# A degree histogram with two one-hot columns per matmul, edges loaded first, and a bias row added by an accumulating DMA

## The diff under test

The edges are the first load on SP's queue. A chunk holds 24 edges per partition (432 columns with padding of -1), and one matmul takes two of its columns: 98 weight columns against 128 moving columns, so that two of the four 49x64 blocks of the result are counts, which are summed later; there are 216 matmuls. DVE's statistics of x stand between the one-hot writes, and its check that edges are sorted stands behind them. SP fills `base_d` with the bias row, and POOL sends the scaled x onto it with an accumulating DMA in place of its own addition. The table has 14 buffers (seven of them in G) in place of seven slots, and ACT's and DVE's splitting of the attention weights stands behind the table.

```diff
-EP, EC = 125, 425
-CH = 25
-NCH = EC // CH
+EP, EC, ECP = 125, 425, 432
+CH = 24
+NCH = ECP // CH
...
+        def pair_buf(n):
+            if n < TB_SLOTS:
+                return tb16[:, n, :, :, :]
+            i = 2 * (n - TB_SLOTS)
+            return G[:P, i // US, i % US:i % US + 2, :].rearrange("p m (h d) -> p m h d", h=2)
...
 # SP
+            sp.dma_start(edg[:, :, :], e3).then_inc(S["edges_in"], 16)
             for i in range(4):
                 sp.dma_start(x_all[:, 7 * i:7 * i + 7, :], xv[:, 7 * i:7 * i + 7, :]).then_inc(S[f"x_in{i}"], 16)
-                if i == 1:
-                    sp.dma_start(edg[:, :, :], e3).then_inc(S["edges_in"], 16)
-                    sp.dma_start(T["nxt"][0:EP - 1, :], e3[1:EP, 0, :]).then_inc(S["nxt_in"], 16)
+            sp.dma_start(T["nxt"][0:EP - 1, :], e3[1:EP, 0, :]).then_inc(S["nxt_in"], 16)
...
+            sp.wait_ge(S["consts"], CONSTS)
+            for i in range(4):
+                sp.dma_start(base_d.rearrange("(t p) d -> p t d", p=P)[:, 7 * i:7 * i + 7, :],
+                             bc_out(T["brow"][:, :], 7)).then_inc(S["base_init"], 16)
+
             sp.wait_ge(S["cnt_sb"], 1)
-            sp.dma_start(cnt_d.rearrange("(a b) -> a b", b=CB), T["cnt_ab"][:, :]).then_inc(S["cnt_out"], 16)
-            sp.wait_ge(S["cnt_out"], 16)
-            sp.dma_start(T["cnt_t"][:, :], cnt_d.rearrange("(t p) -> t p", p=P)).then_inc(S["cnt_in"], 16)
+            for r in range(2):
+                sp.dma_start(cnt_d[r, :].rearrange("(a b) -> a b", b=CB),
+                             T["cnt_ab"][r:2 * CA:2, CB * r:CB * r + CB]).then_inc(S["cnt_out"], 16)
+            sp.wait_ge(S["cnt_out"], 32)
+            sp.dma_start(T["cnt_t"][:, :, :], cnt_d.rearrange("r (t p) -> t r p", p=P)).then_inc(S["cnt_in"], 16)
...
 # POOL
                 pool.wait_ge(S["base_mul"], 7 * i + 7)
-                q = x_all[:, 7 * i:7 * i + 7, :]
-                link(pool.tensor_tensor(q, q, bc_out(T["brow"][:, :], 7), ALU.add))
-                pool.dma_start(bv[:, 7 * i:7 * i + 7, :], q).then_inc(S["base_out"], 16)
+                pool.wait_ge(S["base_init"], 64)
+                pool.dma_start(bv[:, 7 * i:7 * i + 7, :], x_all[:, 7 * i:7 * i + 7, :], accum_op=ALU.add)\
+                    .then_inc(S["base_out"], 16)
...
 # ACT: deg_sqrt and the 14 table_high pairs now stand ahead of the four weight-splitting activations (wrest_hi)
...
 # DVE
-            row_stats(0)
-            row_stats(1)
-            row_scales(0)
-
             dve.wait_ge(S["edges_in"], 16)
-            dve.wait_ge(S["nxt_in"], 16)
             dst = edg[:, :, 1]
             dve.tensor_scalar(ab_i[:, 0, :], dst, 6, None, ALU.logical_shift_right)
             link(dve.tensor_scalar(ab_i[:, 1, :], dst, 63, None, ALU.bitwise_and))
-            dve.tensor_copy(ab_f[:, :, :], ab_i[:, :, :])
-            link(dve.memset(viol[:, :], 0.0))
-            row_stats(2)
-            row_scales(1)
-            row_stats(3)
+            dve.memset(ab_f[:, :, EC:ECP], -1.0)
+            link(dve.tensor_copy(ab_f[:, :, 0:EC], ab_i[:, :, :]))
             dve.wait_ge(S["consts"], 4)
             one_hots(0, 0)
+            row_stats(0)
+            one_hots(1, 1)
+            row_scales(0)
+            row_stats(1)
+            one_hots(2, 0)
+            row_scales(1)
+            row_stats(2)
+            one_hots(3, 1)
             row_scales(2)
-            one_hots(1, 1)
...
+            row_stats(3)
+            one_hots(4, 0)
             row_scales(3)
...
 # PE
-                for j in range(CH):
-                    ins = pe.matmul(CNT[:CA, 0:CB], oneA[:, k, :, j], oneB[:, k, :, j],
-                                    start=first and j == 0, stop=last and j == CH - 1, skip_group_check=True)
+                a2 = oneA[:, k, :, :].rearrange("p a (h j) -> p (a h) j", h=2)
+                b2 = oneB[:, k, :, :].rearrange("p b (h j) -> p h b j", h=2)
+                for j in range(CH // 2):
+                    ins = pe.matmul(CNT[:2 * CA, 0:2 * CB], a2[:, :, j], b2[:, :, :, j],
+                                    start=first and j == 0, stop=last and j == CH // 2 - 1, skip_group_check=True)
```

More of the change, by code:

```diff
@@ L67, in build @@
     xnT_d = nc.dram_tensor("xnT_d", [NT, 128, 4 * P], f32).ap()
-    cnt_d = nc.dram_tensor("cnt_d", [NP], f32).ap()
+    cnt_d = nc.dram_tensor("cnt_d", [2, NP], f32).ap()
     ctx = ExitStack()
@@ L119, in build @@
         ab_i = sb("ab_i", [EP, 2, EC], i32, pro)
-        ab_f = sb("ab_f", [EP, 2, EC], f16, pro)
+        ab_f = sb("ab_f", [EP, 2, ECP], f16, pro)
         posn = sb("posn", [EP, EC], f32, pro)
@@ L125, in build @@
             col=[128, 6], rowv=[128, RW], bn=[128, 2, 5, EXP, 2], bntmp=[128, 2, EXP, 2],
-            nxt=[EP, 2], vs=[EP, 2], cnt_ab=[CA, CB], cnt_t=[NT, P], tot=[NT, 2], ltri=[NT, NT],
+            nxt=[EP, 2], vs=[EP, 2], cnt_ab=[2 * CA, 2 * CB], cnt_t=[NT, 2, P], tot=[NT, 2], ltri=[NT, NT],
             ones=[128, 128], stf=[1, NT], deg=[P, NT], dinv=[P, NT], dS=[P, NT],
@@ L201, in build @@
             "base_mul bsc_ready ln_var ln_std ln_ready xn_ready one_ready one_free cnt_ps cnt_sb cnt_out cnt_in tot_sb cntT_ps "
-            "start_ps starts_sb stf_sb flag_ps flag_sb deg_sb deg_sqrt dinv_sb base_out "
-            "xs_hi tb_ready tb_out0 tb_out1 tb_out2 tb_out3 tb_out4 tb_out5 tb_out6 own_out win_in idx_ready "
+            "start_ps starts_sb stf_sb flag_ps flag_sb deg_sb deg_sqrt dinv_sb base_init base_out "
+            "xs_hi tb_ready tb_out own_out win_in idx_ready "
             "wkv_ready wrest_hi wrest_lo w_hi w_lo bn_v bn_sd bn_ready rT_ps rT_sb wm_ps wm_hi wm_lo pro_over "
@@ L435, in tile_gathers @@
                 gather_unit(1, k)
[L438 to L445, removed]
+            for n_pair in range(NT // 2):
+                pool.wait_ge(S["tb_ready"], n_pair + 1)
+                pool.dma_start(table_d[n_pair * (2 * P):(n_pair + 1) * (2 * P), :].rearrange("(m p) d -> p m d", p=P),
+                               pair_buf(n_pair).rearrange("p m h d -> p m (h d)")).then_inc(S["tb_out"], 16)
             tile_index(0, 0)
-            for slot in range(TB_SLOTS):
-                after(pool, f"tb_out{slot}", 16 * (NT // 2 // TB_SLOTS))
+            pool.wait_ge(S["tb_out"], 16 * (NT // 2))
             for t in range(TG):
@@ L504, in _, with table_high @@
             act.wait_ge(S["cnt_ps"], 1)
-            act.activation(T["cnt_ab"][:, :], CNT[:CA, 0:CB], ACT.Copy).then_inc(S["cnt_sb"], 1)
+            act.activation(T["cnt_ab"][:, :], CNT[:2 * CA, 0:2 * CB], ACT.Copy).then_inc(S["cnt_sb"], 1)
+            act.wait_ge(S["deg_sb"], 1)
+            act.activation(T["deg"][:, :], T["deg"][:, :], ACT.Sqrt).then_inc(S["deg_sqrt"], 1)
+            def table_high(n):
+                buf = pair_buf(n)
+                for m in range(2):
+                    t = n * 2 + m
+                    ins = act.activation(buf[:, m, 0, :], xn[:, t, :], ACT.Copy, scale=T["dS"][:, t:t + 1])
+                ins.then_inc(S["xs_hi"], 1)
+            act.wait_ge(S["dinv_sb"], 1)
+            for pair in range(NT // 2):
+                table_high(pair)
             act.wait_ge(S["wkv_ready"], 2)
@@ L511, in _ @@
             act.activation(onesr[:, :], T["one33"][:, :], ACT.Copy).then_inc(S["wrest_hi"], 1)
[L512 to L526, removed]
             def kv_copy(t, k):
@@ L791, in _ @@
             link(dve.tensor_scalar(ab_i[:, 1, :], dst, 63, None, ALU.bitwise_and))
-            dve.tensor_copy(ab_f[:, :, :], ab_i[:, :, :])
-            link(dve.memset(viol[:, :], 0.0))
-            row_stats(2)
-            row_scales(1)
-            row_stats(3)
+            dve.memset(ab_f[:, :, EC:ECP], -1.0)
+            link(dve.tensor_copy(ab_f[:, :, 0:EC], ab_i[:, :, :]))
             dve.wait_ge(S["consts"], 4)
             one_hots(0, 0)
-            row_scales(2)
-            one_hots(1, 1)
[L801 to L805, removed]
+            row_stats(0)
[6 more added lines that the diff above has]
+            one_hots(3, 1)
+            row_scales(2)
+            row_stats(3)
+            one_hots(4, 0)
             row_scales(3)
@@ L817, in _ @@
             dve.tensor_scalar(T["bntmp"][:, :, :, :], bnv[:, :, 4, :, :], BN_EPS, None, ALU.add).then_inc(S["bn_v"], 1)
-            with dve.Fori(1, NCH // 2) as i:
+            with dve.Fori(2, NCH // 2 - 1) as i:
                 one_hots(i * 2 + 1, 1)
                 one_hots(i * 2 + 2, 0)
+            one_hots(NCH - 1, 1)
+            dve.wait_ge(S["nxt_in"], 16)
+            link(dve.memset(viol[:, :], 0.0))
+            dve.tensor_tensor(viol[:, 0:EC - 1], edg[:, 0:EC - 1, 1], edg[:, 1:EC, 1], ALU.is_gt)
+            link(dve.tensor_tensor(viol[0:EP - 1, EC - 1:EC], edg[0:EP - 1, EC - 1, 1:2], T["nxt"][0:EP - 1, 1:2],
+                                   ALU.is_gt))
+            link(dve.reduce_sum(T["vs"][:, 0:1], viol[:, :], axis=AX))
             dve.wait_ge(S["bn_sd"], 1)
@@ L848, in _ @@
```

(19 more changed lines are left out.)

## What the kernel has to compute

```python
xn = _layernorm(x)
deg = segment_sum(ones(E), dst, N) + 1        # the convolution adds one more loop
dinv = rsqrt(max(deg, 1))
h = xn @ W.T
updated = segment_sum(h[src] * (dinv[src] * dinv[dst])[:, None], dst, N) + b
x = x + a * xn + (1 - a) * updated + attention_mix(xn)   # mix: per-head k, v, q, then an MLP with biases
x = x + mixture_of_8_experts(_layernorm(x))
```

## Baseline

| What | Value |
|---|---|
| median of 3 runs | 895.99 us (893.14 to 900.23) |
| span of the profiled execution | 898.4 us |
| PE busy | 799.9 us, 89% of the span |
| DVE busy | 520.8 us, 58% |
| ACT busy | 448.4 us, 50% |
| POOL busy | 518.6 us, 58% |
| mean granted TensorE clock | 0.971 |

### One profiled run, no edit

How to read it: one execution, slowest core, us unless ns; L and a number is a source line. 1 busy time by engine, 2 the same in 40 slices (tenths; PEclk the granted TensorE clock), 3 DMA queues, 4 the chain that set the end, 5 groups by cost and what they waited for, 6 DMA issues and landing times.

```text
span 898.4 us, 15106 instructions
## 1 busy us (share of the span) xinstructions
PE 799.9 (89%) x4724; PEld 724.4 (81%) x4724; DVE 520.8 (58%) x1091; ACT 448.4 (50%) x746; POOL 518.6 (58%) x527
## 2 busy tenths in 40 slices
PE   0739199996659999999999999999999999998996
PEld 0739167775648999899989998999999998987995
DVE  4896857774474556455655555455455554554453
ACT  2820734541475645555555555555555555454552
POOL 4370467667637677767767776676777777400000
PEclk9999999997869999999999999999999999999998
DMA  9640455555854333533343334433533333200000
GB/s 231 215 143 1 122 166 169 163 159 176 269 182 124 102 105 106 151 109 105 104 144 114 104 109 137 114 102 100 155 104 109 108 109 99 81 1 22 1 1 21
DMA packets 54276, 104.05 MB, mean 116 GB/s; under 512 B 13767, under 2 KB 36839, under 8 KB 54116
## 3 DMA queue, kind: packets, MB, share of 16 engines
q0 software_dynamic: 23520, 65.17, 25.8%
q1 hardware_dynamic: 25684, 26.54, 9.9%
q10 hardware_dynamic: 5040, 11.93, 3.6%
HBM read 84.32 MB, written 19.28 MB: 115 GB/s over the span
## 4 chain that ended last, share of the span: by engine, by line
PE 82%; DVE 6%; DMA 4%; issue 3%; POOL 2%; ACT 1%; SPq 1%; DVEq 0%; POOLq 0%; ACTq 0%; PEldq 0%
PE bank L1338 11%; PE bank L1443 6%; PE bank L1444 6%; PE bank L1445 6%; PE bank L1411 5%; PE bank L1425 5%; PE bank L1412 5%; PE bank L1413 5%; PE bank L1431 5%; PE bank L1426 5%; PE bank L1261 5%; DMA x_all<-x_in 2%; PE bank L1526 2%; POOL G L418 2%; DVE oneB L779 2%
## 5 line engine op out<-in xcount | busy, mean ns | idle before, releaser
L418 POOL DMA_INDIRECT G<-table_d,idx x448 | 466.0, 1040 | 184.1 <-issue 148.0
L617 ACT ACTIVATE t<-bank,bnbi,bnsc 128x448 f32<-128x448 f32 x224 | 156.1, 722 | 160.5 <-PE bank L1431 81.8
L1069 DVE TENSOR_TENSOR h<-t,h 128x896 fp32r<-128x896 f32 x112 | 121.8, 1092 | 192.0 <-ACT h L627 192.0
L627 ACT ACTIVATE h<-t 128x896 fp32r<-128x896 f32 x112 | 105.6, 949 | 68.0 <-PE bank L1445 67.7
L1443 PE MATMUL bank<-whi,h 128*112 128x256 f32 x448 | 130.4, 291 | 3.8 <-DVE acc L1161 3.8
L1444 PE MATMUL bank<-wlo,h 128*112 128x256 f32 x448 | 129.2, 288 | 0.0
L1445 PE MATMUL bank<-whi,h 128*112 128x256 f32 x448 | 129.0, 288 | 0.0
L1338 PE MATMUL bank<-G,oh 128*112 128x512 f16 x448 | 114.8, 400 | 4.6 <-DMA G<-table_d,idx 4.6
L1338 PEld LDWEIGHTS bank<-G,oh 128*112 128x112 f16 x448 | 100.7, 283 | 8.4 <-DMA G<-table_d,idx 4.9
L1411 PE MATMUL bank<-x2T,whi 128*128 128x448 f32 x224 | 89.9, 401 | 0.9 <-DVE x2T L1101 0.9
L1161 DVE SCALAR_TENSOR_TENSOR acc<-bank,wn,acc 112x256 f32<-112x256 f32 x196 | 81.7, 476 | 10.0 <-PE bank L1445 10.0
(11 more groups left out here) (224 smaller groups left out, 1354.9 us busy)
## 6 DMA issues: line engine op xcount, KB each, us to landing
G<-table_d,idx POOLq DMA_INDIRECT x448
xnT_d<-xT ACTq DMA_DIRECT2D x28, 224.0 KB, 2.2
xg<-xnT_d SPq DMA_DIRECT2D x7, 896.0 KB, 5.3
wraw<-wffn_in ACTq DMA_DIRECT2D x7, 768.0 KB, 7.2
x_all<-x_in SPq DMA_DIRECT2D x4, 784.0 KB, 12.1
self_d<-xn SPq DMA_DIRECT2D x4, 784.0 KB, 7.1
base_d<-x_all POOLq DMA_DIRECT2D x4, 784.0 KB, 5.1
table_d<-tb POOLq DMA_DIRECT2D x14, 224.0 KB, 3.7
```

The costliest lines, as they stand in the source:

```text
L418: pool.indirect_dma_start(G[:, u, s, :], None, table_d, bass.IndirectOffsetOnAxis(ap=idx[:, k, u * US + s:u * US + s + 1], axis=0),).then_ ...
L617: act.activation(buf[:, c, :], banks[c][:, 0:GN], ACT.Relu, bias=bnbi[:, l, e, c:c + 1], scale=bnsc[:, l, e, c:c + 1]).then_inc(S[name + " ...
```

## Expected

The prediction took the prologue's chain of waits through the histogram as the bound: the count some 30 us earlier, less about 1 us, 1.6 us and another 1 us, gain 27 us. It forecast 869 us, range 857 to 882.

## Measured

The kernel now needs 1.4% less time.

The changed kernel took 884.52 us (median of 4 runs, 880.92 to 886.7) against 895.5 us before (4 runs); the ratio is 0.9863, 95% interval 0.9833 to 0.9894. Run once more beside the kernel before on another occasion it took 881.52 us (6 runs, 880.58 to 882.81) against 898.04 us, ratio 0.9819 (0.9793 to 0.9845). So the change gains 11.0 and 16.5 us by the medians (12.3 and 16.3 us by the ratios), where 27 us were forecast. The profiled execution (879.1 us) lies at the lower end of these runs, that of before (898.4 us) at the upper end, so their difference of 19.3 us is more than the medians give.

What follows compares the result with a forecast made beforehand.

Steps and rivals of the forecast that it cites:

- Paired matmuls: PE's counting in the prologue: 216 matmuls at 232 ns are again 50 us, as both operands double.
- Counting: Histogram in the prologue: edges loaded first let PE begin near 10 us and end near 60 us.
- DVE's total (47 us): DVE in the prologue: 18 chunks, 33 us, with four rounds of statistics make about 47 us, ending near 56 us.
- The way of the count to the table: After counting: moved violation checks and two more small transfers take back about 1 us.
- the slower base transfers: Accumulating transfers read too, and table writes queue behind them: another 1 us off; a plain one took 5.1 us.
- The way to slower: Four accumulating transfers, each four times 5.1 us, in sequence from 50 us, hold the table until 130 us; about 913 us.
- The weight splitting: Splitting of attention weights, moved behind the table, takes back another 1.6 us.
- What follows: All that comes after the prologue's count and table shifts as a block.

Runs made afterwards that it cites:

- a run where the accumulating transfers were issued 2.9 us later: The changed kernel with oneB laid out so that the 64 low values lie side by side for each edge; 882.96 us, ratio 0.9836.

## Review

### Why the direction was right and the size was not

The main cause of the gain is that POOL no longer adds the bias rows. While it did, its four additions of 4 us each held back DVE's one-hot writes (5.75 us for one that takes 1.02 us undisturbed), and PE, which counts what DVE writes, waited 6.45 + 7.26 = 13.7 us. The kernel before with the accumulating DMA as its only change begins its table 14.2 us earlier and takes 0.9857 of the time, where the whole change gives 16.9 us and 0.9819 to 0.9863; with POOL's additions put back into the changed kernel the ratio is 0.9968 and the table begins 12.7 us later. The Trainium skill, page "SBUF — State Buffer", section "SBUF: two separate sides", says that DVE (in an operation with two SBUF inputs, beside a GpSimd operation that reads SBUF, among others) and GpSimd hold a shared pair of ports one at a time and for a whole instruction. The trace agrees: the writes that meet an addition take turns with it and last 5.1 to 5.7 us.

Point by point, against the forecast of 869 us (857 to 882) for a measured 884.52 us:

- Paired matmuls were expected to save PE no time, at 232 ns each. Right: 229 ns against 117 ns for a single one, and with the pairing undone PE's counting was 50.9 us in place of 50.5 us. Both operands double, and so does the time. With the moving columns side by side the pitch fell to about 170 ns, so part of the price is that columns stand 48 bytes apart. The Trainium skill, page "SBUF — State Buffer", section "Door 1: The DMA port swizzle", says that each access that crosses to a new 16-byte line of SBUF pays a penalty. That run agrees in direction; whether the rest of the price is the weight columns, still 24 bytes apart in it, no run shows.
- Counting was expected from 10 to 60 us. This is the step that failed, by 10 of the missing us. The forecast set DVE's total (47 us) beside PE's (50 us) and took the larger, as if the two overlapped throughout. The totals were about right (DVE's one-hot writes took 31.3 us where 33 were forecast, PE's matmuls 50.5 us), but the overlap was not. All four rounds of statistics, some 3 us each, stand between the first five chunks, so a chunk comes every 4.4 to 5.3 us there, where PE needs 2.75 us (12 matmuls of 229 ns). PE waited 7.4 us, after a start at 11.88 us, and the count was handed over at 69.85 us. After that DVE was ahead and waited for PE in its turn. With the old order put back PE began at 27.26 us, counted unbroken and was done at 76.65 us: a start 15.4 us earlier is worth 6.8 us.
- The way of the count to the table was expected to grow by about 1 us, and another 1 us was set aside for the slower base transfers. The way grew by 4.6 us (from 91.33 to 96.27 us before, 4.9 us; from 69.85 to 79.35 us after, 9.5 us). Of that, some 2 us (1.8 and 2.5 us by two traces) fall on DMA engines busy with the accumulating transfers, shown by the 4.7 us to DVE when they were plain, against 6.5 and 7.2 us; the rest goes to the second transfer (one more than before, where the forecast says two) and the longer transpose. The accumulating transfers landed after 16.5 us in place of 5.1 us. I had charged that to the table writes behind them, which begin at 81.55 us when they are over; what they met was the 12 KB of counts.
- The way of the count may have had more wrong than these 3.6 us (4.6 less the 1 us expected). The count's transfer started near 71 us and landed at 75.02 us; in a run where the accumulating transfers were issued 2.9 us later it landed 2.3 us later, though it started at the same time. If that holds for an earlier count too, one handed over at 60 us, as forecast, would also have waited for the accumulating transfers, and the table would have begun little earlier than it did. No run had its count that early, so this is not shown.
- The way to slower, accumulating transfers of four times 5.1 us one behind the other, did not come: each took about three times as long from issue to landing, but they overlapped, and the DMA share had fallen to 0.05 from 75 to 80 us, within 25 us or so of the first issue (51.63 us). Its price of 913 us is not worked out in the forecast; a table begun at 130 us in place of 96.27 us would make it about 930 us.
- The weight splitting was expected to cost the attention stage 1.6 us. Its first transposes begin at 94.82 us against 110.52 us, 15.7 us earlier where the table is 16.9 us earlier: 1.2 us, about right.
- What follows was expected to shift as a block. It did, within a few us: the changed kernel, measured once more, begins its table 17.7 us earlier and takes 16.5 us less, and with the accumulating DMA alone the two numbers are 14.2 and 13.1 us. The first measurement, 11.0 us less for a table 16.9 us earlier, is the low one. The first gather begins 20.0 us earlier (96.70 against 116.67 us), since with 14 buffers ACT writes the table in 11.3 us in place of 13.8 us, of which 1.8 us were waits for a slot. PE's first sum over gathered rows does not follow it: it begins 18.1 us earlier (115.26 against 133.39 us), and 17.1 us earlier with the accumulating DMA alone and seven slots.

With 31 us forecast at the count's end (91 to 60 us) and 21.5 us found there, and 3.6 us more on the way to the table, the forecast's 27 us shrink to about 14, and 11.0 and 16.5 us were measured.

### What to carry to other kernels

When an engine slows another by sharing its access to SBUF, look for the instruction whose time jumps while the other engine is busy, and price the neighbour's removal first: here that one edit carried most of a change in five parts. Where an engine that writes chunks for another has other work between them, compare the time from chunk to chunk with what the reader needs for one, stretch by stretch, and not the totals. Before a transfer is moved onto the DMA engines, ask which small transfer on the critical path will meet it there. Before packing two columns into one matmul, measure whether its time follows the number of matmuls or the number of columns.

### What was unexpected

- An accumulating transfer to DRAM took 16.5 us from issue to landing for 784 KB, against 5.1 us plain, and a transfer of 12 KB issued under it took 3.95 us against 1.83 us, and 6.53 us when the accumulating transfers had been issued 2.9 us later.
- Laying the moving columns side by side made PE's matmuls some 55 ns shorter but DVE's one-hot write 1750 ns in place of 980 ns, so that the better layout for PE gained 0.2 us at the count's end.
